# FFN chunks 1 to 3 with two pairs of PSUM banks for gate and up, and the down product two steps behind

## The diff under test

In chunks 1 to 3 gate and up of even steps use banks 0 and 1, those of odd steps banks 2 and 3. After gate and up of step `m`, TensorE does the down product of step `m - 2` (before: `m - 1`); the last down products of a chunk follow in the first steps of the next one. The waits of TensorE on `gate_silu` and `hidden_ok` go back by one step. ScalarE waits on a new semaphore, `ht_read`, before it writes a slot of `HT[0]` that the down product of two steps before reads. Scaling and silu of a finished chunk move from step 0 to step 1 of the next chunk, and a row split of ScalarE and VectorE from step 1 to step 0; the load of the first attention weights waits for one gate product more. Chunk 0 keeps its order.

```diff
--- before.py
+++ after.py
@@ -259,7 +259,7 @@
 
 
         bank = [ctx.enter_context(nc.psum_tensor(f"bank{i}", [P, 512], F32)) for i in range(8)]
-        GATE, UP, XB, DOWN = bank[0], bank[1], bank[2:4], bank[4:8]
+        GATE, UP, XB, DOWN = [bank[0], bank[2]], [bank[1], bank[3]], bank[2:4], bank[4:8]
         QB, KB, VB, OB = bank[2], bank[3], bank[1], bank[7]
         SC, ZB = [bank[0], bank[4], bank[5]], bank[6]
         LAST = [QB, KB, OB, VB]
@@ -323,6 +323,7 @@
         hidden_ok = sem("hidden_ok")
         ht_hi = sem("ht_hi")
         ht_lo = sem("ht_lo")
+        ht_read = sem("ht_read")
         down_mm = sem("down_mm")
         down_scaled = sem("down_scaled")
         down_silu = sem("down_silu")
@@ -543,7 +544,7 @@
                         load_wv(0, 0)
                         load_wv(0, 1)
                     if c == B - 1 and m == 8:
-                        sp.wait_ge(gate_mm, MT * c + 7)
+                        sp.wait_ge(gate_mm, MT * c + 8)
                         load_qk(0)
                     slot = (MT - 1) * (c - 1) + m - 1
                     if m == 8 and c < B - 1:
@@ -771,49 +772,66 @@
                                  EXACT_MOVING if exact else PASSES)
                     if stop:
                         mm.then_inc(down_mm, 1)
-
-            def step(c, m, slot, before, exact, split_weights=False, before_up=None, after_up=None):
+                    elif t == TT - 1:
+                        mm.then_inc(ht_read, 1)
+
+            def step(c, m, before, exact, split_weights=False, before_up=None, after_up=None):
 
                 n = MT * c + m
                 first, final = (isinstance(before[1], int) and before[1] == v for v in (0, MT - 1))
                 if split_weights:
                     pe.wait_ge(fw_lo, 3 * m + 3)
-                if isinstance(m, int) and m == 0:
-                    pe.wait_ge(rows_turned, ROW_TURNS * (2 * c - 1))
                 pe.wait_ge(gate_silu, n)
-                project_ffn(GATE, 0, c, m, exact).then_inc(gate_mm, 1)
+                project_ffn(GATE[0], 0, c, m, exact).then_inc(gate_mm, 1)
                 if before_up:
                     before_up()
                 pe.wait_ge(hidden_ok, n)
-                project_ffn(UP, 1, c, m, exact).then_inc(up_mm, 1)
+                project_ffn(UP[0], 1, c, m, exact).then_inc(up_mm, 1)
                 if after_up:
                     after_up()
                 pe.wait_ge(ht_lo, n)
                 down(*before, range(TT), first, final, exact)
 
-            def steps(c, lo, hi, exact, split_weights=False):
-                with pe.Fori(lo // 2, hi // 2) as i:
+            def later_step(c, m, par, before, exact):
+
+                n = MT * c + m
+                free = n if isinstance(m, int) and m == 0 else n - 1
+                if isinstance(m, int) and m == 0:
+                    pe.wait_ge(rows_turned, ROW_TURNS * (2 * c - 1))
+                pe.wait_ge(gate_silu, free)
+                project_ffn(GATE[par], 0, c, m, exact).then_inc(gate_mm, 1)
+                pe.wait_ge(hidden_ok, free)
+                project_ffn(UP[par], 1, c, m, exact).then_inc(up_mm, 1)
+                if before is not None:
+                    first, final = (isinstance(before[1], int) and before[1] == v for v in (0, MT - 1))
+                    pe.wait_ge(ht_lo, n - 1)
+                    down(*before, range(TT), first, final, exact)
+
+            def chunk(c, exact):
+
+                later_step(c, 1, 1, (c - 1, MT - 1, 2), exact)
+                later_step(c, 2, 0, (c, 0, 0), exact)
+                later_step(c, 3, 1, (c, 1, 1), exact)
+                with pe.Fori(2, 5) as i:
                     for par in range(2):
-                        step(c, 2 * i + par, par, (c, 2 * i + par - 1, 1 - par), exact, split_weights)
-
-            def begin_chunk(c, exact):
-
-                step(c - 1, MT - 1, 2, (c - 1, MT - 2, 1), exact)
-                step(c, 0, 0, (c - 1, MT - 1, 2), exact)
+                        later_step(c, 2 * i + par, par, (c, 2 * i + par - 2, par), exact)
+                later_step(c, MT - 1, 0, (c, MT - 3, 0), exact)
 
             def later_chunks(exact):
 
-                begin_chunk(1, exact)
+                step(0, MT - 1, (0, MT - 2, 1), exact)
+                later_step(1, 0, 0, None, exact)
                 with pe.Fori(1, B - 1) as c:
-                    step(c, 1, 1, (c, 0, 0), exact)
-                    steps(c, 2, 10, exact)
-                    begin_chunk(c + 1, exact)
-                step(B - 1, 1, 1, (B - 1, 0, 0), exact)
-                steps(B - 1, 2, 10, exact)
-                step(B - 1, MT - 1, 2, (B - 1, MT - 2, 1), exact)
+                    chunk(c, exact)
+                    later_step(c + 1, 0, 0, (c, MT - 2, 1), exact)
+                chunk(B - 1, exact)
 
             def attention_begins(exact):
 
+                pe.wait_ge(ht_lo, MT * B - 1)
+                down(B - 1, MT - 2, 1, range(TT), False, False, exact)
+                pe.wait_ge(gate_silu, MT * B - 1)
+                pe.wait_ge(hidden_ok, MT * B - 1)
                 pe.wait_ge(qk_loaded, 16)
                 head_product(0, 1, p1_mm)
                 head_product(0, 2, p2_mm)
@@ -839,12 +857,12 @@
             for pair in (0, 1):
                 ks = (2 * pair, 2 * pair + 1)
                 pe.wait_ge(xt_hi, 3 + pair)
-                project_ffn(GATE, 0, 0, 0, False, ks, pair == 0, False, ((0, 0), (1, 0)))
+                project_ffn(GATE[0], 0, 0, 0, False, ks, pair == 0, False, ((0, 0), (1, 0)))
                 pe.wait_ge(xt_lo, 3 + pair)
-                mm = project_ffn(GATE, 0, 0, 0, False, ks, False, pair == 1, ((0, 1),))
+                mm = project_ffn(GATE[0], 0, 0, 0, False, ks, False, pair == 1, ((0, 1),))
             mm.then_inc(gate_mm, 1)
             pe.wait_ge(fw_lo, 2)
-            project_ffn(UP, 1, 0, 0, False).then_inc(up_mm, 1)
+            project_ffn(UP[0], 1, 0, 0, False).then_inc(up_mm, 1)
 
             def check(m):
 
@@ -856,7 +874,7 @@
                                  lo_sums[:, 0:m + 1] if first else lo_sums[:, ds(m, 1)],
                                  start=True, stop=True).then_inc(lo_mm, 1)
 
-            step(0, 1, 1, (0, 0, 0), False, True,
+            step(0, 1, (0, 0, 0), False, True,
                  after_up=lambda: check(FIRST_CHECKED))
 
             def checked_step(m, par):
@@ -866,9 +884,9 @@
                 pe.sem_inc(branching, 1)
                 exact = pe.value_load(exact_flag[:], min_val=0, max_val=1)
                 with pe.If(exact):
-                    step(0, m, par, (0, m - 1, 1 - par), True, True, before_up=lambda: check(m + 1))
+                    step(0, m, (0, m - 1, 1 - par), True, True, before_up=lambda: check(m + 1))
                 with pe.Else():
-                    step(0, m, par, (0, m - 1, 1 - par), False, True, before_up=lambda: check(m + 1))
+                    step(0, m, (0, m - 1, 1 - par), False, True, before_up=lambda: check(m + 1))
 
             with pe.Fori(1, (MT - 1) // 2) as i:
                 for par in range(2):
@@ -1188,10 +1206,13 @@
             def step(c, m, slot, down_of=None, amid=None):
                 n = MT * c + m
                 act.wait_ge(gate_mm, n + 1)
-                nc.scalar.activation(silu_gate, GATE[:], ACT.Silu, scale=ffn_scales[:, ds(m, 1)]).then_inc(gate_silu, 1)
+                nc.scalar.activation(silu_gate, GATE[m % 2 if c > 0 else 0][:], ACT.Silu,
+                                     scale=ffn_scales[:, ds(m, 1)]).then_inc(gate_silu, 1)
                 if amid is not None:
                     amid()
                 act.wait_ge(hidden_ok, n + 1)
+                if c > 0 and m < MT - 1:
+                    act.wait_ge(ht_read, (MT - 1) * c + m - 1)
                 nc.scalar.activation(HT[0][:, slot], hidden, ACT.Copy).then_inc(ht_hi, 1)
                 if down_of is not None:
                     silu_down(down_of, range(TT))
@@ -1220,13 +1241,13 @@
                     if m > 0 and slot < FFN_SLOTS:
                         scale_weights(slot)
 
-                step(c, m, 2 if m == MT - 1 else m % 2, down_of=c - 1 if m == 0 else None, amid=weights)
+                step(c, m, 2 if m == MT - 1 else m % 2, down_of=c - 1 if m == 1 else None, amid=weights)
                 if m == 7 and c < B - 1:
                     split_rows(2 * c, (2, 3))
                 if m > 0 and slot < FFN_SLOTS:
                     split_weights(slot)
-                if m in (1, 2):
-                    split_rows(2 * c - 1, (0, 1) if m == 1 else (2, 3))
+                if m in (0, 2):
+                    split_rows(2 * c - 1, (0, 1) if m == 0 else (2, 3))
                 if m in (7, 8) and c == B - 1:
                     split_rows(2 * c, (2, 3) if m == 7 else (0, 1))
 
@@ -1528,7 +1549,7 @@
                     dve.wait_ge(ht_lo, n)
                 dve.wait_ge(gate_silu, n + 1)
                 dve.wait_ge(up_mm, n + 1)
```

(8 more changed lines are left out.)

## What the kernel has to compute

```python
# x: (4, 512, 512), gate_w and up_w: (1408, 512), down_w: (512, 1408)
def _L0_ffn_ref(x, gate_w, up_w, down_w, gate_s, up_s, down_s):
    b, s, h = x.shape
    xf = x.reshape(b * s, h)
    g = jnp.einsum('th,ih->ti', xf, gate_w) * gate_s
    u = jnp.einsum('th,ih->ti', xf, up_w) * up_s
    hdn = jax.nn.silu(g) * u
    out = jnp.einsum('ti,hi->th', hdn, down_w) * down_s
    return out.reshape(b, s, -1)
x = L0_attn_x
xn = _layernorm(x, axis=-1)
s = _L0_attn_ref(xn, L0_attn_W_Q, ..., L0_attn_b_O)
g = _silu(_L0_ffn_ref(xn, L0_ffn_gate_w, ..., L0_ffn_down_s))
x = x + s * g
```

## Where the time went without the edit

| | us |
|---|---|
| time before, median of 3 runs | 1089.47 (1088.67 to 1091.89) |
| span of the profiled execution, its own time on the page | 1087.3 |
| TensorE matmul (PE) busy | 1065.5 (98%) |
| TensorE weight load (PEld) busy | 707.7 (65%) |
| VectorE (DVE) busy | 809.1 (74%) |
| ScalarE (ACT) busy | 737.2 (68%) |
| GpSimd (POOL) busy | 187.9 (17%) |

### Profiler output for the unedited kernel

The page is one execution under the profiler, slowest core; times in us unless marked ns, Lnnn a source line. Parts: engine busy times, 40 slices in busy tenths (PEclk is TensorE's granted clock), DMA queues, the critical chain, the costliest instruction groups (busy, mean ns, idle before and its releaser), DMA issues.

```text
span 1087.3 us, 21479 instructions
## 1 busy us (share of the span) xinstructions
PE 1065.5 (98%) x7484; PEld 707.7 (65%) x7484; DVE 809.1 (74%) x2012; ACT 737.2 (68%) x1833; POOL 187.9 (17%) x179
## 2 busy tenths in 40 slices
PE   6999999999999999999999999999999999999998
PEld 3444444447777777677777777777777777777764
DVE  7777776776777777777777777777777777776876
ACT  7846565556677777767777777777766666666662
POOL 1000202010001122122212212231000001144434
PEclk9999999999999999999999999999999999999999
DMA  7336667587868879778886897869667667868766
GB/s 280 138 77 184 152 207 182 179 252 195 192 174 215 192 170 245 180 198 204 240 208 165 218 230 164 227 178 261 151 131 201 139 149 183 232 164 225 221 163 171
DMA packets 318676, 207.66 MB, mean 191 GB/s; under 512 B 251888, under 2 KB 284912, under 8 KB 318064
## 3 DMA queue, kind: packets, MB, share of 16 engines
q1 hardware_dynamic: 295872, 179.51, 66.3%
q10 hardware_dynamic: 19344, 15.86, 4.5%
q0 software_dynamic: 3360, 11.01, 2.8%
HBM read 109.87 MB, written 34.60 MB: 133 GB/s over the span
## 4 chain that ended last, share of the span: by engine, by line
PE 81%; ACT 7%; DVE 5%; DMA 4%; issue 1%; POOL 1%; SPq 1%; ACTq 0%; DVEq 0%
PE bank L743 73%; PE bank L934 8%; ACT arena L1317 2%; DMA split_qk<-w_out 1%; ACT arena L1331 1%; POOL arena L630 1%; DMA arena<-arena 1%; DVE arena L1412 1%; DMA split_v<-w_out 1%; ACT w_out L1152 1%; SPq L572 1%; DVE w_out L1428 1%; DVE bank L1715 0%; DMA split_o<-w_out 0%; DMA arena<-x_dram 0%
## 5 line engine op out<-in xcount | busy, mean ns | idle before, releaser
L743 PE MATMUL bank<-XT,arena 128*128 128x256 f16 (+2 forms) x1872 | 311.1, 314 | 1.6 <-ACT arena L1191 0.9
L743 PE MATMUL bank<-arena 128*128 128x512 f16 (+2 forms) x1136 | 269.2, 377 | 0.6 <-DVE arena L1536 0.4
L743 PEld LDWEIGHTS bank<-XT,arena 128*128 128x128 f16 (+1 forms) x1872 | 179.4, 98 | 111.6 <-issue 6.0
L1317 ACT ACTIVATE arena<-bank,neg_max 128x512 f32<-128x512 f32 (+3 forms) x256 | 132.8, 525 | 138.3 <-DVE neg_max L1715 138.3
L743 PE MATMUL bank<-ST,arena 128*128 128x256 f16 x1536 | 199.4, 273 | 1.7 <-ACT arena L1270 1.2
L743 PEld LDWEIGHTS bank<-arena 128*128 128x128 f16 x1136 | 110.9, 98 | 107.0 <-issue 1.3
L743 PEld LDWEIGHTS bank<-ST,arena 128*128 128x128 f16 x1536 | 147.3, 98 | 27.7 <-ACT arena L1274 4.9
L1715 DVE CUSTOM_DVE_ANT_0 bank<-bank,mask 128x512 f32<-128x512 f32 (+3 forms) x256 | 118.1, 517 | 21.0 <-PE bank L743 20.8
L1732 DVE SCALAR_TENSOR_TENSOR arena<-arena,inv_sum 128x512 f16<-128x512 f32 (+3 forms) x256 | 125.8, 553 | 9.1 <-ACT arena L1331 7.1
L1331 ACT ACTIVATE arena<-arena,inv_sum 128x512 f16<-128x512 f32 (+3 forms) x256 | 122.5, 558 | 0.0
L934 PE MATMUL bank<-arena,V 128*128 128x512 f16 x756 | 113.3, 299 | 2.5 <-DMA arena<-arena 2.0
(11 more groups left out here) (132 smaller groups left out, 1547.0 us busy)
## 6 DMA issues: line engine op xcount, KB each, us to landing
arena<-split_qk SPq DMA_DIRECT2D x64, 896.0 KB, 5.3
w_in<-attn_w_dram SPq DMA_DIRECT2D x64, 256.0 KB, 4.4
split_qk<-w_out ACTq DMA_DIRECT2D x28, 256.0 KB, 3.6
arena<-ffn_w_dram SPq DMA_DIRECT2D x8, 768.0 KB, 4.6
arena<-x_dram SPq DMA_DIRECT2D x20, 256.0 KB, 3.7
split_qk<-w_out SPq DMA_DIRECT2D x18, 256.0 KB, 4.0
parked_silu<-arena ACTq DMA_DIRECT2D x4, 1024.0 KB, 4.3
arena<-split_o SPq DMA_DIRECT2D x4, 1024.0 KB, 6.0
```

Source lines behind the costliest of these rows:

```text
L743: mm = nc.tensor.matmul(out, stationary(a, k), moving(b, k), start=first and n == 0 and i == 0, stop=last and n == len(tiles) - 1 and i == ...
L1317: e = nc.scalar.activation(probs[:, at:at + width], SC[b_][:, col:col + width], ACT.Exp, bias=neg_max[:, i:i + 1], scale=-1.0, accum_out=r ...
```

## Forecast, written ahead of the run

The prediction took TensorE, hardly waiting, as the limit where the change acts. From 1089.5 us it took 1.4 us of removed waits and added 0 for ScalarE's new wait: 1088.1 us, range 1086.0 to 1090.8 us.

## Measured

New time over old: 1.0097, so slower.

The changed kernel takes 1099.35 us (median; 1098.83 to 1101.45) against 1089.47 us. The ratio is 1.0097, with a 95% interval from 1.0082 to 1.0112: slower by about 10 us. The profiled execution's span grew from 1087.3 to 1097.1 us.

What follows compares the result with a forecast made beforehand.

Steps and rivals of the forecast that it cites:

- TensorE's old waits would go: FFN chunks 1 to 3 and somewhat beyond: matmul waits of 0.9 + 0.4 + 0.4 = 1.7 us, of which 1.4 us counted as gain.
- banks would come free one step later than needed: Waits on the two banks: silu of a gate may end, and hidden be written, one step later (5.2 us).
- the gain was bounded by the old waits and the cost was nothing: FFN: gain at most 1.7 us, counted as 1.4 us; ScalarE's added wait not seen by TensorE, cost 0.
- The sum: Whole kernel: 1089.5 - 1.4 + 0 = 1088.1 us, within 0.3%.
- An ordinary step: FFN step with down at 104.57 us, hidden at 104.87, next gate at 106.30: silu and hidden already end in time.
- ScalarE had room: Two worst 10 us stretches: ScalarE busy 6.08 and 5.78 us, so not full; its new wait shouldn't reach TensorE.
- TensorE's clock would cost nothing: Two worst 10 us stretches: TensorE busy 9.20 and 9.40 us at the full granted clock; no clock term in the sum.
- The way named for the other side (1094 us): Three chunk ends: ScalarE's new wait delays its splits, TensorE waits some 1.5 us each, 1089.5 + 4.5; slower given 0.07.
- beyond the FFN only the earlier start would show: After the FFN: nothing expected but the earlier start, no separate gain or cost.

## Looking back

### Why the prediction was wrong

The forecast was 1088.1 us, no change to speak of; the kernel took 1099.35 us, ratio 1.0097 [1.0082, 1.0112]. A step of the FFN has a gate, an up and a down product of 8 matmuls each on TensorE. ScalarE's silu of gate and VectorE's product with up (hidden) come in between, and a chunk of tokens has 11 steps, 0 to 10.

**The main cause** is the down product two steps behind, with the moves that come with it. It pulls gate and up of each later step forward against ScalarE and VectorE by one down product (1.73 us) and holds that product back. At the passage from a chunk to the next these engines are the ones that come last, so TensorE stands still with a down product undone. With two bank pairs but down one step behind, the kernel took 1090.48 us, a ratio of 1.0016 [1.0002, 1.0029] to before; with down two steps behind and one bank pair, 1098.98 us (1.0089 [1.0067, 1.0111]), as much as the whole change. Putting the held-back product ahead of gate at the two passages brought 1096.72 us (1.0071 [1.0051, 1.0091]), so at most a part came back, and the interval overlaps that of the changed kernel. What these runs do not separate is the place of down from its companions, above all the scaling and silu of a finished chunk one step later: its store of 1024 KB was issued at 87.35 us in place of 84.20 in chunk 1.

**That TensorE's old waits would go: right.** From 70 to 250 us none of the 1.7 us recorded is left. By start times the old gaps were worth more than the records say, about 2.8 us.

**That banks would come free one step later than needed: wrong at step 0.** A chunk has 11 steps, so step 10 and the next step 0 both use the first pair, and the diff says so (`free = n` where `m == 0`). There gate still waits for silu of the step just before. The prediction passed over it. With the pairs swapped in chunk 2 the wait at the first passage (2.38 us) was gone; in the same kernel without the swap it was 0.72 us.

**That the gain was bounded by the old waits and the cost was nothing: the step that failed.** The sum had no term for the order of TensorE's own work. In the kernel before, silu of step 10 ended 2.17 us before gate of step 0 was due. After, gate was due 2.29 us earlier and silu ended 2.12 us later: a wait of 2.38 us at the first passage, 3.89 us at the second. With the slow matmuls behind them that is 9.40 us. An ordinary step, at which the prediction looked, does not show this margin; the last silu of a chunk does.

**That ScalarE had room, since it is busy 6 of 10 us: wrong.** Its share was the same, but it is a chain: split of a weight, low part on VectorE, store, and only then the next split into that place, with silu behind it in the same queue. Its waits for the stores of query and key weights rose from 12.5 to 20.8 us, and its waits for gate fell from 10.3 to 4.5 us. From 100 to 140 us stores made up 45.8% of the chain that ended last, 36.3% before. One of these waits, 4.02 us in chunk 1, put silu behind; before, the wait in that place was 0.35 us. This is no accident of one execution: from the issue of these two stores to the next split it took 6.5 to 7.1 us in each of the six kernels with down two steps behind, and 3.6 and 4.0 us in the two with one step. In that stretch the loads of x were issued at 94.66 us in place of 93.36 and the store at 97.25 in place of 97.87; that they got into each other's way is likely, but was not tried by itself.

**That TensorE's clock would cost nothing (the sum has no term for it): wrong after the two waits.** The granted clock had a mean of 0.69 from 132.5 to 138.0 us, and the 16 matmuls behind the wait took 5.15 us in place of 3.46. Both passages together: 1.69 + 1.44 = 3.13 us, a third of the 9.40 us lost there. The Trainium skill, "TensorE: Matmul & The Clock Gate", in the section "What's actually happening", has two levels (1.2 and 2.4 GHz) that follow how busy the engine has lately been; the trace agrees, with 0.69 as a mean between them and 1.00 again from 138 us.

**The way named for the other side (1094 us)** was that ScalarE's new wait for the read of hidden's high part, some 0.7 us in each step, makes turned rows or weights late, and TensorE waits 1.5 us at each of three chunk ends. It had the place right, waits at the chunk ends, but not the cause, nor the size. That new wait cost ScalarE 1.8 us once, just ahead of a wait for a store that was longer. And at two of the chunk ends there were 4.07 and 5.33 us with the slow matmuls. At a passage between chunks TensorE waited for turned rows only in other kernels: 2.97 us with the pairs swapped, 2.64 us with the held-back product put first.

**That beyond the FFN only the earlier start would show: wrong by 3.5 us.** The first products of attention took 2.51 us more, in waits for hidden's low part (0.38 us), turned rows (0.29 us) and two that no event explains (0.44 and 1.15 us); some 1.0 us more came later. Longer unexplained waits stand at the first product behind a branch in three of the other kernels (2.51 us with the bank pairs alone, 2.76 us with the pairs swapped, 3.11 us with the loop written out), with down one step behind too, and none in the kernel before. The Trainium skill, "Runtime: NRT & Kernel Launch", in the section "Instruction fetch mechanics", says that a taken branch out of the code already fetched must first fetch its target. Whether it is that here stays open: with the hint of the branch moved one step earlier the two waits shrank from 1.59 to 0.46 us, but TensorE also came to that place later.

What is also open is how the second passage would go without the other limit: with the pairs swapped, TensorE waited 2.97 us there for the turned rows of the next chunk, which depend on the same engines. So the shared bank pair alone does not explain the loss; the engines beside TensorE set the pace there.

### What to carry to other kernels

A step of lag between two products is not only slack for the engines between them: it moves the other products forward and keeps work back, and here that work was missed where the engines beside TensorE were the late ones. Before changing such an order, read the margin at the worst place (the last step of a tile, the first of the next) and what the helper's queue waits for, not the busy shares of an ordinary step. And when buffers alternate by the parity of a step, look at where an odd count makes two neighbours share one.

### What the runs showed of the hardware

TensorE's granted clock fell after some waits and not after others. A wait of 2.23 us by the records (2.38 us from start to start) was followed by a fall: the window from 132.5 to 138.0 us has a granted clock of 0.69. In the kernel with one bank pair, 13 waits of at most 1.3 us were followed by blocks of 16 matmuls at the full rate (3.62 us by the records).

```profile
130.00:132.50 2.50, 0.33 (x2) 0.00 (x0) 1.72 (x4) 1.67 (x3) 0.00 (x0) 1.00 0.60 177
132.50:138.00 5.50, 5.45 (x18) 2.23 (x19) 4.65 (x9) 2.36 (x4) 0.00 (x0) 0.69 0.62 172
138.00:142.00 4.00, 4.00 (x20) 1.78 (x19) 3.27 (x6) 2.12 (x4) 0.00 (x0) 1.00 0.87 209
```

These are windows of the changed kernel at the first passage (busy time and instructions of PE, PEld, DVE, ACT and POOL, then the granted clock, DMA share and GB/s). There the fall shows with the matmuls behind the wait, not in the idle stretch ahead of them; at the second passage the idle stretch from 191 to 195 us has a mean of 0.95 already.

The length of the wait does not decide it alone. At the start of attention TensorE waited 2.51 us with the bank pairs alone and 2.76 us with the pairs swapped, both longer than 2.23 us, and the granted clock behind stayed at 1.00 (256.5 to 259 us and 261.2 to 264 us); with the loop written out it waited 3.11 us at that place, and the clock behind was 0.64 from 264.6 to 269 us.
